# A four-layer graph network on one Trainium2 core: staged node tables, one-hots two groups ahead, a bf16 column row, and normalisations shared by three engines

## The edit

Four edits come together. (1) PE no longer reads `ttab` in the edge-value stage. ACT's new `a_stage` reads the 5 node tiles of a group into its own registers, two groups ahead, and copies the tile's table values (128 x 24 bfloat16, five copies) into a buffer `ADNS` at a fixed place; PE's second matmul reads `ADNS`. (2) `OTB` and `HIA` get four buffers, and DVE makes one-hots two groups ahead. (3) The one-hots of L0, L1 and L3 compare `iotab` instead of `iota`; their output stays float32. (4) `layer_norm` leaves the last 12 of 25 tiles to ACT (`normalise`: Identity with a per-partition scale and bias, for which DVE makes one more small instruction), and `batch_norm` leaves 9 of 24 tiles to PE, as matmuls with ones.

```diff
+LN_SPLIT, BN_SPLIT = 13, 15
...
-        OTB = carve(spread, 4 * HALF * P, 2, HALF * 2 * P)
+        OTB = carve(spread, 0, ABUFS, HALF * 2 * P)
-        HIA = carve(spread, 8 * HALF * P, 2, HALF, NT)
+        HIA = carve(spread, 8 * HALF * P, ABUFS, HALF, NT)
+        ADNS = carve(spread, 9 * HALF * P, ABUFS, HALF, 3, 8)
...
             def node_sums(tile, n):
-                pe.wait_ge(bn_in, n)
-                pe.matmul(bank(7, D), ones[:, 0:1].broadcast_to([P, P]), whole_tiles_sum, start=True, stop=False)
-                last = pe.matmul(bank(7, D), ones[0:LAST, 0:1].broadcast_to([LAST, P]), tile[0:LAST, NT - 1, :], start=False, stop=True)
+                pe.wait_ge(bn_in, 2 * n - 1)
+                for t in range(BN_SPLIT, NT - 1):
+                    pe.matmul(bank(7, D), ones[:, 0:1].broadcast_to([P, P]), tile[:, t, :], start=(t == BN_SPLIT), stop=False)
+                pe.matmul(bank(7, D), ones[0:LAST, 0:1].broadcast_to([LAST, P]), tile[0:LAST, NT - 1, :], start=False, stop=False)
+                pe.wait_ge(bn_in, 2 * n)
+                last = pe.matmul(bank(7, D), ones[:, 0:1].broadcast_to([P, P]), whole_tiles_sum, start=False, stop=True)
...
-            with pe.Fori(0, ITER) as i:
-                ts = tile_registers(ENG.PE, i)
-                for h in range(2):
-                    n = i * 2 + h + 1
+            def a_values(i, g):
+                h, n = g % 2, i * LONG + g + 1
+                pe.wait_ge(ev("a_onehot"), n + ABUFS)
+                pe.wait_ge(ev("a_staged"), n)
+                pe.wait_ge(ev("a_picked"), n)
+                pe.wait_ge(ev("a_adas_copied"), n)
...
-                                             ADNB[:, part, bass.ds(ts[h * HALF + k], 1), :].rearrange("p a b -> p (a b)"),
+                                         ADNS[:, g, k, part, :],
...
+            def normalise(tile):
+                deviation(NT)
+                normed[0] += 1
+                act.wait_ge(ev("ln_scaled"), normed[0])
+                for t in range(LN_SPLIT, NT):
+                    last = act.activation(tile[:, t, :], tile[:, t, :], ACT.Identity, bias=stat[:, 0, t:t + 1], scale=stat[:, 3, t:t + 1])
+                last.then_inc(ev("ln_normed"), 1)
...
+            def a_stage(i, b):
+                ts = tile_registers(ENG.Activation, i, b * HALF, ABUFS * HALF, HALF)
+                for k in range(HALF):
+                    last = copy(ADNS[:, b, k, :, :], ADNB[:, :, bass.ds(ts[k], 1), :].rearrange("p c a b -> p c (a b)"))
+                last.then_inc(ev("a_staged"), 1)
...
                     a_rows(i + ahead // ABUFS, ahead % ABUFS)
+                    a_stage(i + (b + 2) // ABUFS, (b + 2) % ABUFS)
                     a_adas(i, b)
...
                 inverse_deviation(NT)
-                for t in range(NT):
+                link(v.scalar_tensor_tensor(out=stat[:, 0, 0:NT], in0=mean_var[:, :, 0], scalar=-1.0, in1=stat[:, 3, 0:NT],
+                                            op0=ALU.mult, op1=ALU.mult))
+                v.sem_inc(ev("ln_scaled"), 1)
+                for t in range(LN_SPLIT):
...
+                v.wait_ge(ev("ln_normed"), normed[0])
...
-                link(v.tensor_reduce(whole_tiles_sum, tile[:, 0:NT - 1, :].rearrange("p t f -> p f t"), AX_X, ALU.add))
+                v.sem_inc(bn_in, 1)
+                link(v.tensor_reduce(whole_tiles_sum, tile[:, 0:BN_SPLIT, :].rearrange("p t f -> p f t"), AX_X, ALU.add))
...
-                v.wait_ge(ev("a_picked"), i * ABUFS + b + 1)
-                ts1(OTB[:, h, :], BCAST[:, b, :], pcol[:, 0:1], ALU.is_equal)
+                if not isinstance(i, int) or m >= 2:
+                    v.wait_ge(ev("a_picked"), m - 1)
+                ts1(OTB[:, b, :], BCAST[:, b, :], pcol[:, 0:1], ALU.is_equal)
...
                 for b in range(ABUFS):
-                    a_onehot(i + (b + 1) // ABUFS, (b + 1) % ABUFS)
+                    a_onehot(i + (b + 2) // ABUFS, (b + 2) % ABUFS)
                     a_pick(i, b)
...
-                tt(OH01[:, h * HALF:(h + 1) * HALF, :], iota[:, :].unsqueeze(1).broadcast_to(column),
+                tt(OH01[:, h * HALF:(h + 1) * HALF, :], iotab[:, :].unsqueeze(1).broadcast_to(column),
```

More of the change, by code:

```diff
@@ L547, in _ @@
             pe.wait_ge(ev("slots_loaded"), 32)
-            with pe.Fori(0, ITER) as i:
-                ts = tile_registers(ENG.PE, i)
-                for h in range(2):
-                    n = i * 2 + h + 1
-                    pe.wait_ge(ev("a_onehot"), n + ABUFS)
-                    pe.wait_ge(ev("a_picked"), n)
-                    pe.wait_ge(ev("a_adas_copied"), n)
-                    for k in range(HALF):
-                        for part in range(3):
-                            pe.matmul(bank(h)[:, k * NT * HEADS:(k + 1) * NT * HEADS], OTP[:, h, k, 1, :],
-                                      ADNB[:, part, :, HEADS:2 * HEADS], start=(part == 0), stop=(part == 2))
-                        for part in range(3):
-                            last = pe.matmul(bank(2 + h)[:, k * 8:(k + 1) * 8], OTP[:, h, k, 0, :],
-                                             ADNB[:, part, bass.ds(ts[h * HALF + k], 1), :].rearrange("p a b -> p (a b)"),
-                                             start=(part == 0), stop=(part == 2))
-                    last.then_inc(ev("a_values"), 1)
+            def a_values(i, g):
[5 more added lines that the diff above has]
+                for k in range(HALF):
+                    for part in range(3):
+                        pe.matmul(bank(h)[:, k * NT * HEADS:(k + 1) * NT * HEADS], OTP[:, g, k, 1, :],
+                                  ADNB[:, part, :, HEADS:2 * HEADS], start=(part == 0), stop=(part == 2))
+                    for part in range(3):
+                        last = pe.matmul(bank(2 + h)[:, k * 8:(k + 1) * 8], OTP[:, g, k, 0, :],
+                                         ADNS[:, g, k, part, :],
+                                         start=(part == 0), stop=(part == 2))
+                last.then_inc(ev("a_values"), 1)
+            by_groups(pe, a_values)
             pe.wait_ge(stage_done, STAGE["edge_values"])
@@ L852, in _ @@
                 a_rows(0, b)
+            act.wait_ge(ev("slots_loaded"), 32)
+            for b in range(2):
+                a_stage(0, b)
             with act.Fori(0, GROUPS // ABUFS) as i:
@@ L1204, in a_pick @@
                                 AX_X, ALU.add).then_inc(ev("a_picked"), 1)
-            a_onehot(0, 0)
+            for b in range(2):
+                a_onehot(0, b)
             with v.Fori(0, GROUPS // ABUFS) as i:
                 for b in range(ABUFS):
-                    a_onehot(i + (b + 1) // ABUFS, (b + 1) % ABUFS)
+                    a_onehot(i + (b + 2) // ABUFS, (b + 2) % ABUFS)
                     a_pick(i, b)
-            a_onehot(GROUPS // ABUFS, 1)
-            a_pick(GROUPS // ABUFS, 0)
-            v.wait_ge(ev("a_picked"), 2 * ITER + 1)
-            a_pick(GROUPS // ABUFS, 1)
+            for b in range(2):
+                a_pick(GROUPS // ABUFS, b)
             v.wait_ge(ev("a_rows_landed2"), (GROUPS // ABUFS + 1) * 16)
```

36 lines of the change are left out of this document (20 added, 16 removed).

## What the kernel has to compute

```
L0 (attention, 4 heads)  h = x @ W;  alpha = leaky(a_src[src] + a_dst[dst])
                         softmax of alpha over each dst; out = segment_sum(alpha * h[src], dst)
                         x = LN(relu(LN(BN(out)) + BN(x @ res_W)) + x)
L1 (graph convolution)   segment sum of h[src] over dst with degree scales, relu, LN, residual, LN
L2 (relations)           per-edge mix of 4 bases by edge type, scatter-add by node, LN
L3 (messages)            MLP on (x[src], edge_attr) with LN and gelu, segment sum, update, LN, gelu, LN
```

## Baseline

| what | value |
|---|---|
| median of 3 runs | 5707.21 us (5705.53 to 5707.76) |
| the profiled execution, its own time | 5708.69 us |
| its span, first to last instruction | 5706.8 us |
| mean granted PE clock over the span | 0.716 of full speed |
| busy: PE, DVE, POOL, ACT | 71%, 64%, 70%, 33% |
| edge-value stage, 98 to 690 us | 592 us |
| softmax terms, 690 to 825 us | 135 us |
| L0 sum stage, 825 to 1440 us | 615 us |
| L1, 1625 to 2720 us | 1095 us |
| L2, 2830 to 4355 us | 1525 us |
| L3, 4475 to 5600 us | 1125 us |

### Profiler output for the unedited kernel

The page is one execution under the profiler, slowest core; times in us unless marked ns, Lnnn a source line. Parts: engine busy times, 40 slices in busy tenths (PEclk is TensorE's granted clock), DMA queues, the critical chain, the costliest instruction groups (busy, mean ns, idle before and its releaser), DMA issues.

```text
span 5706.8 us, 119109 instructions
## 1 busy us (share of the span) xinstructions
PE 4036.3 (71%) x24045; PEld 3010.9 (53%) x24046; DVE 3649.0 (64%) x10855; ACT 1865.0 (33%) x5770; POOL 3982.9 (70%) x3352
## 2 busy tenths in 40 slices
PE   3666539999267777777577777777773788888884
PEld 3555528888245555555355555555552455555553
DVE  5676786667844444444655555555554688888886
ACT  0000011212011111111365666665562344444442
POOL 4767787772067777777288888888884477777771
PEclk6555555555555555555788888888886899999997
DMA  5666526654042322222144444444444444544441
GB/s 118 190 187 191 162 81 177 177 174 124 3 131 72 73 73 73 73 74 72 12 35 35 35 35 36 36 36 36 35 36 76 118 134 133 135 135 134 134 133 39
DMA packets 396078, 536.69 MB, mean 94 GB/s; under 512 B 86434, under 2 KB 273900, under 8 KB 396001
## 3 DMA queue, kind: packets, MB, share of 16 engines
q0 software_dynamic: 213152, 301.19, 27.7%
q1 hardware_dynamic: 134897, 125.62, 7.3%
q10 hardware_dynamic: 47952, 109.14, 6.7%
HBM read 408.63 MB, written 127.00 MB: 94 GB/s over the span
## 4 chain that ended last, share of the span: by engine, by line
POOL 22%; PE 20%; issue 18%; DMA 18%; DVE 17%; ACT 3%; SPq 1%; DVEq 1%; ACTq 1%; POOLq 0%
POOL ACCB L468 15%; DMA acc_dram<-GR,ARENA 12%; PE WIDE L621 9%; POOL acc_dram L477 5%; DMA ARENA<-p_dram,SRCI 4%; POOL ARENA L494 3%; DVE ACCB L1021 3%; DVE ARENA L1203 2%; DVE ARENA L1021 2%; PE WIDE L730 2%; PE WIDE L557 2%; DVE T L1021 2%; PE WIDE L712 1%; DVE ARENA L1554 1%; ACT GR L818 1%
## 5 line engine op out<-in xcount | busy, mean ns | idle before, releaser
L477 POOL DMA_INDIRECT acc_dram<-GR,ARENA x830 | 1283.3, 1546 | 351.2 <-ACT GR L818 220.8
L460 POOL DMA_INDIRECT GR<-h_dram,SRCI x830 | 942.3, 1135 | 342.3 <-issue 244.0
L494 POOL DMA_INDIRECT ARENA<-p_dram,SRCI x830 | 866.6, 1044 | 302.8 <-issue 154.4
L468 POOL DMA_INDIRECT ACCB<-h_dram,SRCI x830 | 864.5, 1042 | 274.3 <-issue 252.1
L659 PE MATMUL WIDE<-ACCB 128*128 128x128 f32 x1660 | 634.1, 492 | 333.2 <-DMA ACCB<-h_dram,SRCI 278.8
L818 ACT ACTIVATE ACCB<-WIDE (+2 forms) x1667 | 641.5, 385 | 390.2 <-PE WIDE L789 327.4
L730 PE MATMUL WIDE<-ACCB 128*128 128x128 f32 x3320 | 596.1, 309 | 234.4 <-issue 234.4
L730 PEld LDWEIGHTS WIDE<-ACCB 128*128 128x128 f32 x3320 | 543.9, 220 | 391.1 <-issue 283.5
L776 PE MATMUL WIDE<-W1es,GR 128*128 128x320 f32 x1660 | 633.0, 464 | 148.3 <-DVE ARENA L1021 119.7
L818 ACT ACTIVATE ARENA<-WIDE 128x40 f32 (+3 forms) x525 | 197.2, 376 | 1580.4 <-PE WIDE L677 571.2
L1463 DVE SCALAR_TENSOR_TENSOR ACCB<-WIDE,ARENA,ACCB 128x128 f32<-128x128 f32 x1660 | 568.1, 351 | 185.4 <-ACT ACCB L929 170.0
(11 more groups left out here) (316 smaller groups left out, 6605.1 us busy)
## 6 DMA issues: line engine op xcount, KB each, us to landing
T<-pairs_dram ACTq DMA_DIRECT2D x167, 320.0 KB, 4.0
g_dram<-GR SPq DMA_DIRECT2D x166, 320.0 KB
ACCB<-g_dram ACTq DMA_DIRECT2D x166, 320.0 KB
ARENA<-src_rows_dram SPq DMA_DIRECT2D x166, 160.0 KB, 3.1
GR<-h_dram,SRCI POOLq DMA_INDIRECT x830
ACCB<-h_dram,SRCI POOLq DMA_INDIRECT x830, 2.9
acc_dram<-GR,ARENA POOLq DMA_INDIRECT x830
GR<-in_attr SPq DMA_DIRECT2D x830, 16.0 KB
```

Of the source, the lines that this page charges most:

```text
L460: pool.indirect_dma_start(GR[:, q, :], None, h_dram[:, :], row_of(j)).then_inc(landed[q], 16)
L468: pool.indirect_dma_start(GX[:, q, :], None, h_dram[:, :], row_of(j)).then_inc(l1_landed[q], 16)
L477: pool.indirect_dma_start(acc_dram[q % NACC][:, :], bass.IndirectOffsetOnAxis(ap=SCI[:, j:j + 1], axis=0), GR[:, q, :], None, compute_op=A ...
L494: pool.indirect_dma_start(HC3[:, j % RING3, :], None, p_dram[:, :], bass.IndirectOffsetOnAxis(ap=SRCI[:, j:j + 1], axis=0)).then_inc(lande ...
```

## Measured

Faster: a run takes 1.7% less time than it did.

The changed kernel takes 5608.43 us (median of 4 runs, 5599.99 to 5610.43); the kernel before, run beside it, 5706.37 (median of 4, 5704.78 to 5707.76). The ratio is 0.983, with a 95% interval of 0.9815 to 0.9839: 98 us less, where 87 were forecast. The profiled execution is the shortest of the four (5599.99 us, span 5598.2); its first gather is issued at 81.0 us and not at 87.6, and PE's first product with `W0s` waits 9.2 us for loads and not 14.9, so some 7 us between the two traces belong to their start and not to the change.

What follows compares the result with a forecast made beforehand. No engine was full in the edge-value stage, PE's uncounted table reads making 162 of its 236 us idle; PE paced the L0 sums. 5706.8 - 70 (L0 sums) - 12 (layer norm) - 5 (batch norm) = 5620 us, range 5580 to 5665.

Steps and rivals of the forecast that it cites:

- The edge-value stage: First stage: 2.8 us a group with ACT and DVE nearly level, 477 us in all, ending 115 us earlier.
- The 12 us of start-up: Edge-value stage: 12 us for the first loads, added to 465 us of groups to give 477.
- The third rival: Edge-value stage: ACT's table reads take up to 3.03 us, a group 4.7, the stage 792; 5890 us; chance 0.04.
- What is late next: L0 sums: the gathers, not made faster, set their end at 1365 and not 1435 us, -70 of the 115.
- The tail: End of L0 sums: 15.6 us from the last gather through store, load and matmul to the last group's end.
- waits for the ring: Gathers in the edge-value stage: POOL's 58 us of waits for SP's stores would grow; 1.43 us a gather taken.
- The sums' own rate, 3.7 us a group,: L0 sums: PE's own rate, 610/166 = 3.7 us a group, would end them at 1320 from a start at 710.
- The first rival: Gathers hold their pace and the L0 sums never starve, so the whole 115 us is kept: 5575 us; chance 0.17.
- The second: Rival: DMA engines bound the gathers, 1.55 us each in the edge-value stage; sums gain only 28: 5662 us; chance 0.17.
- The norms: Layer norm, seven calls, 1.7 us each, -12 us; batch norm, four sums, 1.3 us each, -5 us.
- The row `iotab`: One-hots of L0, L1 and L3: at most 8 ns each, 4 us for 498; taken as 0.

Runs made afterwards that it cites:

- all five kernels above: Changed kernel, 5608.43 us; with float32 row in two L0 comparisons, 5613.08; with two-slot pieces, 5570.78; pieces plus comparisons exchanged, 5540.43; pieces plus one-head message multiplication, 5516.95.

## Afterwards

### Why the prediction was right

It said 5620 us, 5580 to 5665; measured were 5608.4. Step by step:

- **The edge-value stage: 477 forecast, 445 measured.** DVE sets it, at 2.68 us a group, where its own sum was 2.72 and 2.8 was taken. That 2.72 and 2.68 are so near is in part luck: DVE's instructions overlap, so that it is busy 390/166 = 2.35 a group and not 2.57; the hand-over to the reduction is 24.4/166 = 0.15 as forecast; and 31.6/166 = 0.19 of waits for the loads of `BCAST` were not in the sum. The 12 us of start-up that were added are not there. ACT's reads have a median of 1.14 us, as its reads in L3 had the earlier trace rows, though single ones go up to 2.35; its copies of 24 values start 0.12 us apart, far under the 0.2 bound, so ACT isn't level with DVE. The third rival had no ground in the median; its threshold left out the 12 us of its own sum (a read of 2.0 us makes 166 x 3.68 + 12 = 623, 31 us more than 592 and not 17). One step was wrong and cost nothing: two groups ahead was given a share in the gain, and it has none. Another was loose: PE's loop steps beside the read weren't counted, so that PE with its reads needs 3.46 us a group and not the 2.14 + 0.99 that follow from it, which is why two ahead alone does nothing.
- **What is late next: -70 forecast, -85 measured** (-91.5 less the 6.6 of the start). The cap was named rightly, the gathers. They went at 1.42 and 1.46 us, forecast 1.43 and 1.50. Their end stayed at 1330.8 where 1349 was forecast: of these 18 us 6.6 are the start and some 10 the pace in the sums (445 gathers at 1.46, where the forecast's 639/430 is 1.49). The tail took 12.7 and not 15.6. The reason given for the pace, waits for the ring, holds in the edge-value stage (61 us). For the sum stage the prediction took over the 1.50 of before without a cause; there are no such waits in it, and POOL's own time, held up by DVE, is the cause. That the pace carried over is luck in so far: the same work of DVE stands beside the gathers in both kernels (227 of 336 took over 1.0 us before, 259 of 445 now).
- **The sums' own rate, 3.7 us a group,** was read as PE's. It isn't: PE's own rate is 3.41, and the earlier trace rows had it nearly, with 570 us of PE's work on 166 groups, 3.43. In before, too, the sums were held up by gathers and stores, through PE's table reads. This didn't change the sum, as the gathers ended later than either rate.
- **The first rival** (the gathers keep pace, 5575) didn't come about. Pieces of two slots reach its time, 5571, but not by its way: the gathers go at 1.28 in the edge-value stage and at 1.53 beside the sums, which still starve at the end. **The second** (the DMA engines bound, 1.55 each) is refuted: at a DMA share of 0.81 they take 1.28 and wait for stores 3.9 us in all, so more traffic didn't mean more waits. (By its own terms, 70 less 39, it came to -31 and not -28.)
- **The norms: -17 forecast, -16.0 measured** (7.6 + 2.9 + 1.3 + 4.2), with two misses that cancel. ACT's instructions start 0.386 us apart, forecast 0.36, so a layer norm gains 1.4 and not 1.7 us. The estimate from the Trainium skill's prices, "ScalarE: Activation LUTs", What ACT_TABLE_LOAD costs, was 386 ns apart and 1.4 a call, and the trace agrees (4.72 us for 12). The batch-norm sums take 4.8 to 5.6 us, forecast 5.6, and so gain 1.3 to 2.2 and not 1.3 each.
- **The row `iotab`: 0 forecast, 0 measured.**

Of what the profile was to show, these came out so: no table read on PE in the stage, DVE over 85% busy, L0's PE waiting for loads at the end, the sums' end within 30 us of 1365, the loops of L1, L2 and L3 within 2 us. These did not: the stage took 445 us and not 465 to 530, ACT's reads were at 1.1 us in the median but 15 of 164 took over 1.7, and the last gather was not at 1340 to 1360.

### What to carry to other kernels

When a stage is made faster and another stream runs through it and the next one, the end of that stream is the new end: forecast it from its own pace, not from the stage's. An engine that the trace shows waiting for another may be bound by its own instruction sequence; a table read in front of the first matmul isn't counted as busy, and only taking it away tells. And before a POOL stream is called bound by transfers, its instructions should be sorted by what DVE does at the moment when each starts (here 0.94 us beside an idle DVE, up to 1.60 in its work): then it is DVE's work and its timing that can be changed. Sorted by a later moment, the same gathers gave a wrong rule.

The fastest kernel here that does the whole work and has an interval is the changed one with pieces of two slots, 0.978 of before; with the two comparisons exchanged as well it took 5540 us, once.

### What the runs showed of the hardware that was not expected

- A gather on POOL takes 0.94 us when it starts beside an idle DVE. When it starts in one of the comparisons or the message multiplication, whose two inputs both lie in SBUF, it ends 0.82 us behind that instruction's end (where that is later than 0.94 us after its start), in the sum stages of all five kernels above (0.81 to 0.84). A gather that starts in the first 0.07 us of such an instruction isn't held, and the instruction itself then takes up to 0.89 us and not 0.82. The Trainium skill, "SBUF — State Buffer", Who interferes with whom, says that a DVE instruction with two SBUF inputs contends with POOL's reads of SBUF, and that the order of issue decides which of the two waits. The trace agrees with both. In the edge-value stage of the changed kernel no gather that starts in DVE's multiplication with an operand in PSUM is held (0 of 81), and few that start in its reduction (5 of 113); the small comparison for `HIA` holds 40 of 51 and the one for `OTB`, with one large input, 16 of 49, but both are short, and the median there is 0.944 us.
- A read of table values into registers costs 0.59 or 1.24 us for most reads of five values and 1.08 to 3.5 us for ten, and its length depends on what runs beside it: for five values on PE up to 2.44 us in the L0 sums with stores of five slots, 1.73 with stores of two, 1.26 without gathers and stores.
